# First experts: first weights stationary from a tile that VectorE copies per block, GELU straight into the down product's operand

### What is the reference?

```python
def _moe_mlp(x, gate_w, gate_b, w1, w2):       # w1 (8, 256, 1024), w2 (8, 1024, 256)
    b, n, d = x.shape
    xf = x.reshape(b * n, d)
    logits = xf @ gate_w + gate_b
    one_hot = jax.nn.one_hot(jnp.argmax(logits, axis=-1), E, dtype=xf.dtype)
    h = jax.nn.gelu(jnp.einsum('td,edh->teh', xf, w1), approximate=True)
    y = jnp.einsum('teh,ehd->ted', h, w2)
    out = jnp.einsum('te,ted->td', one_hot, y)
    return out.reshape(b, n, d)
```

### Which lines change?

The up product is turned round. The first weights become the stationary operand and the rows the moving one, so that the product comes out with hidden features on the partitions, and GELU writes it straight into the down product's operand. The stationary operand is read from a tile `w_up`, into which VectorE copies the 128x2048 first weights of the block's expert. The transposes of the hidden tile on TensorE and VectorE's copies of them are gone. The up product has two pairs of banks, and the loop takes two blocks a round.

```diff
-            (block_in, block_inT, hid, hidT, block_out, back) = carve(work, [D, D, HID, HID, D, TILES * D])
+            (block_in, block_inT, hidT, block_out, w_up) = carve(work, [D, D, HID, D, DK * HID])
+            back = work[:, 0:TILES * D]
...
-            bank_up = [bank[:, 1 + i, :] for i in range(2)]
-            bank_hT = [bank[:, 3 + i, :].rearrange("p (k n) -> p k n", k=4) for i in range(2)]
+            bank_up = [[bank[:, 1 + 2 * par + i, :] for i in range(2)] for par in range(2)]
...
-                step(0, first=True)
-                with eng.Fori(1, NBLK - 1) as b:
-                    step(b)
-                step(NBLK - 1, last=True)
+                step(0, 0, first=True)
+                with eng.Fori(0, (NBLK - 3) // 2) as i:
+                    step(2 * i + 1, 1)
+                    step(2 * i + 2, 0)
+                step(NBLK - 2, 1)
+                step(NBLK - 1, 0, last=True)
...
-                def up(b, e, first=False):
+                def up(b, par, first=False):
                     eng.wait_ge(inT_ready, b + 1)
-                    if not first:
-                        eng.wait_ge(hid_ready, b)
+                    eng.wait_ge(w_up_ready, b + 1)
                     for i in range(2):
-                        for k in range(DK):
-                            t = eng.matmul(bank_up[i], block_inT[:, k],
-                                           big[:, bass.ds(e * (DK * HID) + k * HID + i * 512, 512)],
-                                           start=k == 0, stop=k == DK - 1)
+                        for m in range(4):
+                            at = (4 * i + m) * P
+                            for k in range(DK):
+                                t = eng.matmul(bank_up[par][i][:, m * P:(m + 1) * P],
+                                               w_up[:, k * HID + at:k * HID + at + P], block_inT[:, k],
+                                               start=k == 0, stop=k == DK - 1)
                     t.then_inc(up_done, 1)
 
-                def transpose_hidden(b, first=False):
...
-                def down(b, e, first=False):
-                    eng.wait_ge(hidT_ready, b + 1)
+                def down(b, e, first=False):
+                    eng.wait_ge(hid_ready, b + 1)
...
-                def step(b, first=False, last=False):
+                def step(b, par, first=False, last=False):
                     own = expert(b)
                     if not last:
-                        following = expert(b + 1)
                         transpose_in(b + 1)
-                    transpose_hidden(b, first=first)
-                    if not last:
-                        up(b + 1, following)
+                        up(b + 1, 1 - par)
                     down(b, own, first=first)
...
                     if not first:
-                        eng.wait_ge(hidT_done, b)
+                        eng.wait_ge(down_done, b)
                     for i in range(2):
-                        t = eng.activation(hid[:, i * 512:(i + 1) * 512], bank_up[i], ACT.Gelu_apprx_tanh)
+                        t = eng.activation(hidT[:, 4 * i:4 * i + 4], bank_up[par][i].rearrange("p (m n) -> p m n", m=4),
+                                           ACT.Gelu_apprx_tanh)
                     t.then_inc(hid_ready, 1)
...
-                def hidden(b, first=False):
-                    eng.wait_ge(hidT_done, b + 1)
+                def weights_in(b, first=False):
+                    e = eng.value_load(owner[0:1, bass.ds(b, 1)], min_val=0, max_val=E - 1)
                     if not first:
-                        eng.wait_ge(down_done, b)
-                    for i in range(2):
-                        t = eng.tensor_copy(hidT[:, 4 * i:4 * i + 4], bank_hT[i])
-                    t.then_inc(hidT_ready, 1)
+                        eng.wait_ge(up_done, b)
+                    eng.tensor_copy(w_up, big[:, bass.ds(e * (DK * HID), DK * HID)]).then_inc(w_up_ready, 1)
...
                     if not last:
+                        weights_in(b + 1)
                         rows_in(b + 1)
-                    hidden(b, first=first)
                     rows_out(b, first=first)
 
+                eng.wait_ge(owner_ready, 1)
+                eng.wait_ge(experts_loaded, 16 * 16)
+                weights_in(0, first=True)
                 rows_in(0, first=True)
```

More of the change, by code:

```diff
@@ L1250, in experts_top1 @@
             hid_ready = sem(f"{L}_hid_ready")
-            hidT_done = sem(f"{L}_hidT_done")
-            hidT_ready = sem(f"{L}_hidT_ready")
+            w_up_ready = sem(f"{L}_w_up_ready")
             down_done = sem(f"{L}_down_done")
@@ L1364, in pe, with gelu @@
                 transpose_in(0, first=True)
-                up(0, expert(0), first=True)
+                up(0, 0, first=True)
                 steps(eng, step)
             def act(eng):
-                def gelu(b, first=False):
+                def gelu(b, par, first=False):
                     eng.wait_ge(up_done, b + 1)
                     if not first:
-                        eng.wait_ge(hidT_done, b)
+                        eng.wait_ge(down_done, b)
                     for i in range(2):
-                        t = eng.activation(hid[:, i * 512:(i + 1) * 512], bank_up[i], ACT.Gelu_apprx_tanh)
+                        t = eng.activation(hidT[:, 4 * i:4 * i + 4], bank_up[par][i].rearrange("p (m n) -> p m n", m=4),
+                                           ACT.Gelu_apprx_tanh)
                     t.then_inc(hid_ready, 1)
[L1377 to L1380, removed]
+                gelu(0, 0, first=True)
+                with eng.Fori(0, (NBLK - 1) // 2) as i:
+                    gelu(2 * i + 1, 1)
+                    gelu(2 * i + 2, 0)
             def dve(eng):
```

### What did one profiled run look like?

One profiled execution on the slowest core, in us unless ns is written; L12 is line 12 of the kernel. 1 busy time (PEld: TensorE's weight loads), 2 busy tenths in 40 slices (PEclk: granted clock), 3 DMA queues, 4 the chain that ended last, 5 costly groups with the idle time before them and its releaser, 6 DMA issues.

```text
span 1291.7 us, 32777 instructions
## 1 busy us (share of the span) xinstructions
PE 1064.3 (82%) x13528; PEld 809.2 (63%) x13529; DVE 619.9 (48%) x1183; ACT 470.4 (36%) x1351; POOL 214.2 (17%) x502
## 2 busy tenths in 40 slices
PE   6999999868988389992899999988999867619980
PEld 3777777557766246661577777767877645518870
DVE  3666666435767322222366666652433536423322
ACT  1555565236656111110355665612323234301110
POOL 3110111231221300002311110111000110350015
PEclk9999999789988689997899999978999979659995
DMA  3111111694010110002011111524000080011213
GB/s 128 51 37 40 43 42 49 165 372 138 4 51 19 61 32 25 32 28 84 28 43 43 43 42 36 174 90 179 2 1 0 1 261 4 1 54 52 56 46 97
DMA packets 55113, 85.70 MB, mean 66 GB/s; under 512 B 8272, under 2 KB 35423, under 8 KB 54704
## 3 DMA queue, kind: packets, MB, share of 16 engines
q1 hardware_dynamic: 49760, 69.16, 17.0%
q0 software_dynamic: 5232, 14.78, 3.9%
HBM read 71.25 MB, written 13.37 MB: 66 GB/s over the span
## 4 chain that ended last, share of the span: by engine, by line
PE 40%; DVE 3%; issue 3%; ACT 2%; POOL 2%; DMA 1%; POOLq 0%; ACTq 0%; DVEq 0%
PE bank L1583 5%; PE bank L331 4%; PE bank L2285 4%; PE bank L341 4%; PE bank L2274 3%; PE bank L366 2%; PE bank L1588 2%; PE bank L388 2%; PE bank L1620 2%; PE bank L356 1%; PE bank L383 1%; PE bank L1611 1%; POOL scratch_in L2231 1%; PE bank L1892 1%; PE bank L1562 1%
## 5 line engine op out<-in xcount | busy, mean ns | idle before, releaser
L454 ACT ACTIVATE big<-bank,softmax_max 128x257 f32<-128x257 f32 x256 | 120.2, 482 | 95.1 <-DVE softmax_max L521 95.0
L331 PE MATMUL bank<-big,xw 128*128 128x256 f32 x512 | 137.7, 392 | 0.0
L341 PE MATMUL bank<-xw,big 128*128 128x256 f32 x512 | 121.1, 379 | 0.0
L527 DVE COPY big<-bank 128x512 f32<-128x512 f32 x128 | 88.5, 691 | 48.9 <-PE bank L366 48.8
L331 PEld LDWEIGHTS bank<-big,xw 128*128 128x128 f32 x512 | 87.3, 190 | 31.0 <-issue 24.0
L341 PEld LDWEIGHTS bank<-xw,big 128*128 128x128 f32 x512 | 92.6, 190 | 10.8
L366 PE MATMUL bank<-consts,big 128*128 128x128 f32 x512 | 81.9, 283 | 5.2 <-DVE big L527 5.0
L521 DVE TENSOR_REDUCE softmax_max<-bank 128x4 f32<-128x1028 f32 x64 | 78.0, 1219 | 6.2 <-PE bank L356 6.2
L366 PEld LDWEIGHTS bank<-consts,big 128*128 128x128 f32 x512 | 59.2, 142 | 32.8 <-DVE big L527 25.5
L536 DVE TENSOR_TENSOR big<-big,softmax_inverse 128x1028 f32<-128x1028 f32 x64 | 78.7, 1229 | 2.2
L276 POOL TENSOR_TENSOR big<-big,consts 128x32 f32<-128x32 f32 x64 | 16.3, 255 | 377.0 <-DVE big L536 377.0
(11 more groups left out here) (319 smaller groups left out, 1941.9 us busy)
## 6 DMA issues: line engine op xcount, KB each, us to landing
big<-in_ctxT SPq DMA_DIRECT2D x64, 257.0 KB, 2.7
big<-in_L_ffn_w SPq DMA_DIRECT2D x16, 1024.0 KB, 12.5
big<-in_L_ffn_w1T SPq DMA_DIRECT2D x8, 1024.0 KB, 13.7
big<-in_L_ffn_w2T SPq DMA_DIRECT2D x8, 1024.0 KB, 12.0
scratch_in<-zeros POOLq DMA_DIRECT2D x2, 1280.0 KB, 14.8
work<-scratch_in SPq DMA_DIRECT2D x16, 160.0 KB, 2.4
scratch_out<-work POOLq DMA_DIRECT2D x16, 160.0 KB, 2.3
big<-in_L_attn_Wkv SPq DMA_DIRECT2D x1, 2048.0 KB, 11.2
```

Source lines behind the costliest of these rows:

```text
L331: t = eng.matmul(bank_k[:, m], wk[:, k, m * P:(m + 1) * P], ctxT[b % 2][:, k, 0:2 * P], start=k == 0, stop=k == DK - 1)
L341: t = eng.matmul(bank_v[:, c], ctxT[b % 2][:, k, c * P:(c + 1) * P], wv[:, k], start=k == 0, stop=k == DK - 1)
L454: t = eng.activation(probs[b % 2][:, r], bank_s[:, r], ACT.Exp, bias=neg_max[:, b % 2, r:r + 1], accum_out=row_sum[:, b % 2, r:r + 1])
L527: eng.tensor_copy(probsT[:, c], bank_pT).then_inc(pT_ready, 1)
```

### How fast was the old version?

| | before |
|---|---|
| time, median of 3 runs | 1295.05 us (1294.54 to 1301.12) |
| the profiled execution's own time | 1293.48 us |
| its span in the trace | 1291.7 us |
| TensorE matmuls busy, whole span | 1064.3 us (82%) |
| TensorE matmuls busy, 455 to 590 us | 126.23 us of 135.00 |
| VectorE busy, 455 to 590 us | 34.98 us |
| ScalarE busy, 455 to 590 us | 16.28 us |
| granted clock, 540 to 566 us | 1.00 |
| from one block's first up product to the next one's | 8.63 us (551.05 to 559.68) |

### Faster or slower?

New time over old: 1.0337, so slower.

| | before | after |
|---|---|---|
| time, median | 1294.80 us (4 runs, 1292.99 to 1301.12) | 1338.53 us (4 runs, 1336.75 to 1340.01) |
| ratio to before, 95% interval | | 1.0337 (1.0305 to 1.0368) |
| the profiled execution's own time | 1293.48 us | 1337.96 us |
| its span | 1291.7 us | 1336.0 us |
| first up product of the loop to the end of the last copy out | 457.15 to 590.62: 133.5 us | 456.18 to 628.02: 171.8 us |

The kernel is slower by 44 us, 3.4%, outside the forecast range of 1308 to 1329. The loop over blocks holds 38.4 us of the 44.3 us by which the span grew. From here on a round is the work on one block.

The account below looks back on a forecast made before the run. TensorE sets the loop's pace, waiting on VectorE's chain between blocks. About 1.65 us more per block gives +21 us over 13 full rounds, the ends about -1 us: sum +20 to +21 us, 1316 us, range 1308 to 1329.

Parts of the forecast that it names:

- The chain of VectorE sets the loop, and the copy is added to it: Between blocks, TensorE waits on VectorE's copy out and scaling; weight copy 1.39 us plus number 0.3 us add about 1.65 us.
- The transposes taken away free almost nothing: In the loop, the eight transposes (1.04 us) lie beside VectorE's longer chain, so removing them frees almost nothing.
- The forecast's other side: VectorE's weight copy runs beside the down product: about 8.3 us a block instead of 8.63, 1289 us; no separate chance given.
- The up product keeps its length: In each block, 32 matmuls of 128 columns at 0.11 us take 3.5 us, against 3.5 us before.
- The first round even, the last one 1 us better: At the loop's ends: first round about even; last loses a 1.48 us wait but waits for GELU, about -1 us.
- The clock: In the loop, granted clock 1.00 before; may fall with TensorE idle about 3 us in each 10, towards 1329 us and past.

### Why was the prediction wrong?

The prediction said slower, 1316 us with a range of 1308 to 1329. The direction was right, and so was the cost that it summed; the time was 1338.53 us, because a second cost, which it named, stood in the sum as nothing. A round is the work on one block; 13 of the 15 are full ones. Point by point:

- **The chain of VectorE sets the loop, and the copy is added to it: right.** Program order on VectorE puts the copy of the expert's first weights between the copy out of one block and the scaling of the next rows. The forecast was 1.65 us a round, from a copy of 1.39 us and 0.3 us for the expert's number. The copy took 1.23 us and the number 0.43 or 0.73 us in turn; copy out to up product grew from 1.35 to 2.77 or 3.08 us, 1.58 us on average. That the total came so close is in part luck: the copy was put 0.16 us too long and the number 0.1 to 0.4 us too short. With the clock held, by extra matmuls on TensorE in the gap, the kernel took 1316.16 us; that it is the forecast's own 1316 is luck too, as it lies 24 us above the 1291.86 us of the kernel before on that chip, where the forecast had 21. With the copy moved under the down product, and all else of the change kept, it took 1294.12 us against 1291.86 us before, no measurable difference (ratio 1.0013, 0.9993 to 1.0033).
- **The transposes taken away free almost nothing: right.** They lay beside VectorE's chain. Even with the copy out of the way a round took 8.54 and 8.70 us in turn (533.25 to 541.95 is 8.70), against 8.63 us before, because the copy out and the scaling stay between two blocks. The forecast's other side, the copy beside the down product, was priced at 8.3 us a round and 1289 us in all; built, it gave no gain, because the copy out and the scaling alone still leave TensorE idle for 0.9 to 1.2 us a round.
- **The up product keeps its length: nearly right, at the full clock.** The forecast's 32 matmuls are 32 records of 16 matmuls, which leaves its sum as it is. The product took 3.67 us from its start to the start of the down product, against 3.54 us before: 0.13 us a round that the forecast did not have.
- **The first round even, the last one 1 us better: right.** The first gave 0.3 us, the last 0.9 us.
- **The clock: the step that failed.** The prediction noted that the clock was 1.00 and that with TensorE idle about 3 us in each 10 it may fall, and left this to "the upper end of the range and past it"; the sum took the clock as kept, without a reason. It fell in 11 of 13 rounds. In them the up product took 5.2 to 5.5 us instead of 3.84, 17 us in all. The claim is shown, not argued: with eight idle matmuls in the gap, and the chain as long as before, the kernel went from 1338.53 to 1316.16 us and every up product after the first was back at 3.84 us; 17.0 us of the gain lay in the loop (154.8 against 171.8 us). With these 17 us the forecast's sum would have been 1333 us, past its own range.

The sum as it should have been, from the two traces: 13 rounds x (1.58 + 0.13) us = 22.2 us for chain and product, 17.0 us for the clock, -1.1 us for both ends: 38.1 us against the 38.4 us that the loop grew. Behind the loop 6.9 us more were lost, in stages that the change does not touch: the same 7148 matmul records kept TensorE busy 566.2 us instead of 555.9, at a mean granted clock of 0.87 instead of 0.89. In the three other kernels that stretch took 1.8 to 2.3 us longer than in the kernel before. Why the changed kernel lost more there was not tried and stays open.

So the main cause of the measured outcome is the place of the new copy: on the chain that TensorE waits for, in each of 13 rounds, it costs 1.6 us directly and leaves TensorE idle for 2.7 to 3.0 us, and that idle stretch costs up to 1.6 us more by the clock, 17 us in all. The turned product, with the transposes gone and the copy off the chain, changes the time by nothing that can be measured (ratio 1.0013, 0.9993 to 1.0033).

The Trainium skill bears on this in "TensorE: Matmul & The Clock Gate", section "Loop structure matters more than you think": whether matmuls stay warm is decided by the loop nest, and a copy out on VectorE does no harm where the next matmuls follow at once. The traces agree: with the copy under the down product the granted clock was 1.00 from the second up product to the last, and with the copy that the next matmuls wait for it was 0.88 over the same stretch (0.50 at 508 us).

### What carries over to other kernels?

Before an operation is moved to an engine with time to spare (VectorE was busy 35 of 135 us in this loop), look where in that engine's program order it lands: work that needs only the next-but-one input can be issued ahead of the wait for the current output, and here that one move was worth 42 to 44 us. When a change takes filler such as transposes from TensorE and lengthens what it waits for, price the gap twice, once as waiting and once as the matmuls behind it at half speed. If a gap can't be closed, work that nobody needs may pay: eight idle matmuls a round gave back 20 to 22 us here, 17 of them in the loop itself.

### What did the runs show of the hardware?

- **Idle stretch and clock.** In this loop, with 7.5 to 9.3 us of work between the gaps, an idle stretch of 0.4 to 1.2 us a round never took the clock away from the second round on; 2.2 us took it once in 13 rounds; 2.7 to 3.0 us took it in 11 of 13. Of the 11 falls six came within the last 0.6 us of the idle stretch (as at 507.7 us) and five 1.2 to 1.5 us into the up product behind it (as at 521.3 us). And the same gap costs nothing in one round (the up product at 485.64 us took 3.84 us) and 1.4 us in another (the one at 508.02 us took 5.28 us).
- **Transposes in the gap.** In the kernel of before with the copy put on the chain, ten transposes lay in the gap, and the stretch without any other matmul was 3.0 to 3.3 us long (533.29 to 536.58 us in one round). In the changed kernel it was 2.9 to 3.3 us with two transposes at its start (505.1 to 508.02 us in one round), yet the clock fell 11 times there and once here. The Trainium skill says in "TensorE: Matmul & The Clock Gate", "Part 4: PE-mode transpose", that a transpose doesn't count as busy in the way a matmul does; by that, ten transposes should have kept the clock no better than two, and what was measured speaks against it. The rounds of the two kernels also differ in length (10.4 us against 10.2 to 12.0 us) and no run changed the transposes alone, so that they kept the clock is not shown.
- **An fp32 copy within SBUF.** 1024 columns took 0.693 us and 2048 took 1.227 us: 1024 more columns in 0.534 us, 1.9 a nanosecond, and about 0.16 us fixed. From PSUM, 256 columns took 0.425 us and 512 took 0.680 us: 256 more in 0.255 us, 1.0 a nanosecond. That agrees with the Trainium skill, "VectorE: DVE Perf Modes", section "Mode 2×_2P — use both read ports for one tensor", which gives single-source fp32 operations twice the rate within SBUF only. Doubling the 0.69 us, as the prediction did, counted the fixed part twice.
- **A number loaded into a register of VectorE.** In the changed kernel, whose loop takes two blocks at a time, the copy that needs the expert's number started 0.43 us after the copy out had ended in one of the two and 0.73 us in the other; in the kernel of before with the copy added, whose loop takes one block at a time, it was 0.71 to 0.75 us in every pass but the first.
